# Gated rows of an expert layer in buffers of 384 columns, turned whole and copied out by one ScalarE instruction

## The chip, the cores and the metric

The kernel runs on one core of one Trainium2 chip. The metric is the device time of one execution in microseconds (us); the median of several runs counts. One further execution was taken by the hardware profiler, and all rows below come from that one. Engines are named as the profile names them: PE is TensorE's matmuls, PEld its weight loads, DVE is VectorE, ACT is ScalarE, POOL is GpSimd, SP is the queue that issues most transfers.

## What is computed

A graph-attention layer and a transformer layer with eight routed experts, on 128 graphs of 128 nodes with 128 features. The part that the change touches is the expert layer: each of the 16,384 rows goes to the two experts that its router picks, and each expert is a gated layer with 341 hidden columns.

```python
x = x + gnn(layernorm(x), adj)
x = x + ffn(layernorm(x))

# inside ffn, after attention and router (top 2 of 8 experts):
for e in range(NE):                       # NE = 8, HID = 341
    hh = silu(flat @ w1[e].T) * (flat @ w3[e].T)
    out = out + weights[:, e:e + 1] * (hh @ w2[e].T)
```

## The kernel before, in words

Four graphs form one group, and there are 32 groups. The main loop runs over them with a software pipeline written by hand: in one pass (a body) the engines work on the graph layer of group g (steps G), on the attention of group g-1 (A), on output projection and routing of group g-2 (T) and on a window of eight expert tiles (E for tiles 0 to 6 of this window, F for the last tiles of the window before). The order of these steps on each engine is a written list per engine (ORDER in the middle of the run, FILLING at its start, DRAINING at its end, when only expert tiles are left). Engines meet through semaphores; nothing is reordered at run time. 264 expert tiles of 128 rows are worked off, 33 windows of eight.

One expert tile r goes through these steps, named by their letter in the lists:

- `x`: SP has loaded 128 routed rows into `xt`; PE transposes them (line 1329), ACT copies the result to `xT` (787).
- `u`: PE multiplies `xT` with the expert's w1 (1342) and w3 (1345), 341 columns each. ACT makes the gate `sg` from the first product (781), DVE multiplies it to `hg` (1115).
- `g` on DVE: `hu` = second product times `hg` (1123), 128 rows of 341 columns. There are two buffers `hu`, used in turn.
- `t`: PE transposes `hu` in three pieces of 128, 128 and 85 columns into PSUM bank `m2` (1354). ACT then copies them to `hsT`: the first two pieces by one instruction (793, 128 partitions by 256 columns), the third by another (794, 85 partitions by 128 columns). The second one signals the semaphore `hsT`.
- `d`: PE waits for `hsT` and multiplies the three pieces with w2 into the same bank (1361, six matrix instructions of 128 or 85 rows). DVE weighs the result to `ys` (1133), POOL adds it to the output in memory by an indirect transfer (634).

The list `HC` holds the pieces: offset and width (0, 128), (128, 128), (256, 85). The down projection of a tile reads 85 partitions of the third piece. The step `t` of PE waits for `ys` of the tile before, since product and transposed pieces share a bank; ACT's copy waits until the product that read the same `hsT` buffer two tiles ago is done. DVE writes its constants in a function `constants()` at the start, after the small loads have landed.

```python
def out_h(r):                             # ACT, step t
    act.wait_ge(S["htr"], k8 + r + 1)
    if late(k8, 1) or r >= 2:
        act.wait_ge(S["yp"], k8 + r - 1)
    act.activation(hsT[r % 2][:, 0:2, :].rearrange("p a b -> p (a b)"), hs_p[:, 0:256], ACT.Copy)
    act.activation(hsT[r % 2][0:HC[2][1], 2, :], hs_p[0:HC[2][1], 256:384], ACT.Copy).then_inc(S["hsT"], 1)
```

Of the kernel before, what the change touches and what calls it, by code (L numbers as in the profile page):

```python
# [12 lines left out]
ACT = mybir.ActivationFunctionType  # L13
AX = mybir.AxisListType

B, L, C = 128, 128, 128
# [4 lines left out]
NE, HID = 8, 341  # L21
# [3 lines left out]
HC = [(0, 128), (128, 128), (256, HID - 256)]  # L25
# [273 lines left out]
def gnn_moe_block(nc, x, xt_h, adj, W, WT, att_h, ln1, ln2, wqkv, wo, router,  # L299
                  w1, w3, w2, rope_h, ident_h, causal_h, before_h, small_h, queue_h, pick_h, out):  # L300
    ctx = ExitStack()
    with ctx:  # L302
        def sb(name, shape, dt=F32):
            return ctx.enter_context(nc.sbuf_tensor(name, shape, dt))

        def sem(name):
            return ctx.enter_context(nc.semaphore(name))

        def two(name, shape, dt=F32):
            return [sb(f"{name}{i}", shape, dt) for i in range(2)]  # L310
# [8 lines left out]
        ident = sb("ident", [128, 128])  # L319
# [79 lines left out]

        xt = [sb(f"xt{i}", [128, ROW]) for i in range(RING)]  # L400
        ys = [sb(f"ys{i}", [128, C]) for i in range(RING)]
        xT, sg, hu, hsT = two("xT", [C, 128]), two("sg", [128, HID]), two("hu", [128, HID]), two("hsT", [128, 3, 128])
        hg, ln2h = two("hg", [128, HID]), sb("ln2h", [C, 1])

        bank = [ctx.enter_context(nc.psum_tensor(f"bank{i}", [128, 512], F32)) for i in range(8)]
# [2 lines left out]
        x_p, h1_p, h3_p, hs_p, y_p = m0, m0, m1, m2, m2  # L408
# [12 lines left out]
        S = {n: sem("s_" + n) for n in names}  # L421
# [3 lines left out]
        def late(v, k):  # L425

            return not isinstance(v, int) or v >= k
# [215 lines left out]
        def _(act):  # L643
# [9 lines left out]
            def steps(g, p):  # L653
                a, t, pa = g - 1, g - 2, 1 - p
# [134 lines left out]
                def out_h(r):  # L789
                    act.wait_ge(S["htr"], k8 + r + 1)  # L790
                    if late(k8, 1) or r >= 2:
                        act.wait_ge(S["yp"], k8 + r - 1)
                    act.activation(hsT[r % 2][:, 0:2, :].rearrange("p a b -> p (a b)"), hs_p[:, 0:256], ACT.Copy)  # L793
                    act.activation(hsT[r % 2][0:HC[2][1], 2, :], hs_p[0:HC[2][1], 256:384], ACT.Copy).then_inc(S["hsT"], 1)  # L794

                return {"st": st_, "hN": hN_, "h": h, "v": v, "kk": kk_, "wo": wo_, "f": f_, "lt": lt_, "lg": lg_, "rank": rank, "v1": values1, "v2": values2,
                        "p1": exp1, "s2": exp2, "o1": out1, "o2": out2, "x": out_x, "u": gate, "t": out_h}
# [7 lines left out]
        def _(dve):  # L805
# [12 lines left out]
            def constants():  # L818

                dve.wait_ge(S["ld_c"], 16 * NCONST)  # L820
                dve.memset(onesb[:], 1.0)
                dve.memset(ohb[:, GB, :], 0.0)
                dve.tensor_copy(causal[:], tmp_f[:, 0, :])
                dve.tensor_copy(before[:], tmp_f[:, 1, :])
                dve.tensor_copy(runc[1][:], region0)
                for q in range(2):
                    dve.tensor_scalar(fx[q][:, :, :, C].bitcast(I32), small[:, 3 * NE + 1:NSMALL].rearrange("p (k b) -> p k b", k=2),
                                      float(q * GB * L), None, ALU.add)
                dve.tensor_scalar(ln2h[:], ln2c[:], 0.5, None, ALU.mult)
                dve.memset(dend[:], 0.0)  # L830
                dve.tensor_copy(taken[0][:], queue[:, 0:NE + 1])
                dve.tensor_copy(taken[1][:], queue[:, 0:NE + 1])
                dve.tensor_scalar(projw[:], projw[:], ln1c[:], None, ALU.mult)
                dve.tensor_scalar(rout[:], rout[:], ln2c[:], None, ALU.mult).then_inc(S["prep"], 1)

            def steps(g, p):
                a, t, pa = g - 1, g - 2, 1 - p
# [280 lines left out]
                def gated(r):  # L1118
                    dve.wait_ge(S["h3"], k8 + r + 1)
                    dve.wait_ge(S["hg"], k8 + r + 1)  # L1120
                    if late(k8, 1) or r >= 2:
                        dve.wait_ge(S["htr"], k8 + r - 1)  # L1122
                    dve.tensor_tensor(hu[r % 2][:], h3_p[:, 0:HID], hg[r % 2][:], ALU.mult).then_inc(S["hu"], 1)  # L1123

                def weigh(r):
                    dve.wait_ge(S["yp"], k8 + r + 1)
# [5 lines left out]
                    else:  # L1132
                        dve.tensor_scalar(ys[r][:], y_p[:, 0:C], xt[r][:, C + 1:C + 2], None, ALU.mult).then_inc(S["ys"], 1)  # L1133

                return {"nx": nx, "na": na, "sp": sp_, "z": z_, "wo": wo_, "q": q_, "kk": kk_, "lg": route1, "id": number, "le": scaled, "lw": weights,
                        "rank": route2, "tab": tab, "c": term1, "p1": scores1, "s2": max2, "ot": ot, "rb": rb, "yT": yT_, "u": gate, "g": gated, "d": weigh}

            steps(-1, 1)["nx"]()
            begin()
            constants()  # L1140
            phase1(dve, steps, "dve")


        @block.tensor
        def _(pe):
# [15 lines left out]
            def steps(g, p):  # L1161
                a, t, pa = g - 1, g - 2, 1 - p
# [186 lines left out]
                def turn_h(r):  # L1349
                    pe.wait_ge(S["hu"], k8 + r + 1)  # L1350
                    if late(k8, 1) or r:
                        pe.wait_ge(S["ys"], k8 + r)
                    for c, (o, n) in enumerate(HC):
                        last = pe.transpose(hs_p[0:n, c * 128:(c + 1) * 128], hu[r % 2][:, o:o + n], ident[:])  # L1354
                    last.then_inc(S["htr"], 1)

                def down(r):
                    _, w2_e = held.pop((g, r))
                    pe.wait_ge(S["hsT"], k8 + r + 1)
                    for c, (o, n) in enumerate(HC):  # L1360
                        last = pe.matmul(y_p[:, 0:C], hsT[r % 2][0:n, c, :], w2_e[c],  # L1361
                                         start=c == 0, stop=c == 2)
                    last.then_inc(S["yp"], 1)

                return {"yT": yT_, "ot": ot, "st": st_, "lt": lt_, "hN": hN_, "wo": wo_, "h": h_, "t": turn_h, "q": q_, "k": k_, "f": f_, "lg": lg_,
                        "rank": rank, "p1": term1, "s2": score2, "o1": probs1, "o2": probs2, "v1": values1, "v2": values2,
                        "x": turn_x, "u": up, "d": down}
# [36 lines left out]
```

## Time and profile before

| | us |
|---|---|
| median of 3 runs | 1569.83 (1568.92 to 1570.31) |
| the profiled execution, own time | 1569.04 |
| its span, first to last instruction | 1567.2 |
| PE busy | 1398.8 (89%) |
| DVE busy | 1191.0 (76%) |
| ACT busy | 1090.1 (70%) |
| POOL busy | 943.8 (60%) |

The span is 1.8 us less than the profiled execution's own time; that remainder lies outside the instructions. A duration in the profile runs from an instruction's start to its end, and on one engine the next one may start before the last has ended, so durations of neighbours overlap. In a timeline the starts tell how often an engine can begin a new instruction; "x4" there merges four equal instructions in a row. "[0.71 <-ACT hsT L794]" says that the engine was idle for 0.71 us before the row, and that the ACT instruction of line 794 ended that wait.

### The profile page before, as it was taken

The page shows a single profiled execution, that of the slowest core. Times are in us where ns is not written, and L with a number is a line of the kernel's source. Part 1 is how long each engine was busy: PE and PEld are TensorE (multiplying, and loading weights), DVE is VectorE, ACT ScalarE, POOL GpSimd, SP SyncE. Part 2 cuts the span into 40 slices and gives each one's busy share as a digit, 9 for nine tenths or more (in the row PEclk, how much of TensorE's full clock was granted, in tenths as well). Part 3 has the DMA queues.
Part 4 walks back from the last instruction along what each step waited for, and adds up shares of the span by engine and source line. Part 5 has one row for each costly group of instructions (what it writes and reads, how often), then busy time and mean ns, then how long its engine had stood idle before and what let it go on. Part 6 is the DMA issues. An engine that isn't in the chain of part 4 may idle for free. (4 is left out here: it accounts for less than half of the span.)

```text
span 1567.2 us, 38948 instructions
## 1 busy us (share of the span) xinstructions
PE 1398.8 (89%) x10646; PEld 1001.1 (64%) x10646; DVE 1191.0 (76%) x3952; ACT 1090.1 (70%) x4326; POOL 943.8 (60%) x848
## 2 busy tenths in 40 slices
PE   5677888999999999999999999999999999888785
PEld 3455666667667666666776666666666767665453
DVE  4457788878888888888888888888888887874432
ACT  4566667777887777777777878777777778754331
POOL 1134467666666766766666766766666667566333
PEclk9666999999999999999999999999999999999887
DMA  6011233333333333333333333333332332223221
GB/s 176 14 40 43 54 67 67 59 66 64 61 65 57 69 69 69 68 65 59 67 67 68 60 67 55 69 71 67 67 66 59 64 68 44 50 54 61 40 33 20
DMA packets 175634, 95.98 MB, mean 61 GB/s; under 512 B 33173, under 2 KB 171069, under 8 KB 175165
## 3 DMA queue, kind: packets, MB, share of 16 engines
q0 software_dynamic: 46208, 34.51, 15.9%
q1 hardware_dynamic: 128253, 58.79, 14.4%
q8 instruction: 91, 1.49, 0.4%
q14 instruction: 122, 1.00, 0.2%
q10 hardware_dynamic: 960, 0.20, 0.1%
HBM read 41.65 MB, written 43.40 MB: 54 GB/s over the span
## 5 line engine op out<-in xcount | busy, mean ns | idle before, releaser
L634 POOL DMA_INDIRECT out<-ys,xt x264 | 421.4, 1596 | 283.1 <-DMA out<-ys,xt 199.3
L618 POOL DMA_INDIRECT routed<-fx,slot x256 | 266.4, 1041 | 138.1 <-DVE fx L1034 70.8
L1361 PE MATMUL bank<-w_s,hsT 128*128 (+1 forms) x1584 | 240.8, 289 | 26.3 <-ACT hsT L794 26.3
L1361 PEld LDWEIGHTS bank<-w_s,hsT 128*128 128x128 f32 (+1 forms) x1584 | 204.3, 195 | 69.8 <-ACT hsT L794 56.0
L1342 PE MATMUL bank<-w_s,xT 128*128 x528 | 211.8, 483 | 16.8 <-issue 11.3
L730 ACT ACTIVATE p<-ub,nm 128x128 f32<-128x128 f32 x512 | 198.7, 397 | 7.0 <-DVE nm L937 5.9
L1345 PE MATMUL bank<-w_s,xT 128*128 x528 | 200.0, 461 | 1.4 <-DVE hu L1123 1.4
L1115 DVE SCALAR_TENSOR_TENSOR hg<-sg,bank 128x341 f32<-128x341 f32 x264 | 133.6, 506 | 84.3 <-ACT sg L781 84.3
L781 ACT ACTIVATE sg<-bank,xt 128x341 f32<-128x341 f32 x264 | 146.0, 553 | 71.4 <-PE bank L1342 65.3
L741 ACT ACTIVATE p<-bank,nm 128x128 f32<-128x128 f32 x512 | 180.8, 372 | 7.9 <-DVE nm L943 6.3
L1158 PE MATMUL bank<-ident,p 128*128 128x128 f32 x1024 | 167.2, 290 | 13.0 <-ACT yU L767 4.9
L787 ACT ACTIVATE xT<-bank 128x128 f32<-128x128 f32 x264 | 72.7, 275 | 151.2 <-PE bank L1329 150.4
L1354 PE MATMUL bank<-ident,hu 128*128 128x128 f32 (+1 forms) x792 | 136.6, 282 | 25.0 <-DVE ys L1133 9.5
L793 ACT ACTIVATE hsT<-bank 128x256 f32<-128x256 f32 x264 | 103.3, 391 | 70.8 <-PE bank L1354 70.6
L1354 PEld LDWEIGHTS bank<-ident,hu 128*128 128x128 f32 (+1 forms) x792 | 94.8, 146 | 78.9 <-issue 43.1
L1123 DVE TENSOR_TENSOR hu<-bank,hg 128x341 f32<-128x341 f32 x264 | 134.2, 508 | 10.2 <-issue 0.9
L1158 PEld LDWEIGHTS bank<-ident,p 128*128 128x128 f32 x1024 | 119.8, 148 | 30.8 <-issue 15.1
L1345 PEld LDWEIGHTS bank<-w_s,xT 128*128 128x128 f32 x528 | 102.5, 195 | 56.7 <-DVE hu L1123 4.4
L1133 DVE TENSOR_SCALAR ys<-bank,xt 128x128 f32<-128x128 f32 x248 | 86.0, 347 | 48.9 <-PE bank L1361 40.6
L943 DVE TENSOR_REDUCE nm<-bank 128x4 f32<-128x512 f32 x128 | 87.3, 686 | 45.8 <-PE bank L1255 45.7
L741 ACT ACTIVATION_READ_ACCUMULATOR p<-bank,nm 128x1 f32 x512 | 108.5, 212 | 0.0
L924 DVE COPY tb<-bank 128x512 f32<-128x512 f32 x128 | 87.7, 685 | 22.6 <-PE bank L1237 21.8
(174 smaller groups left out, 3005.7 us busy)
## 6 DMA issues: line engine op xcount, KB each, us to landing
xt<-routed SPq DMA_DIRECT2D x264, 65.5 KB, 1.9
xT_in<-in_xt SPq DMA_DIRECT2D x32, 256.0 KB, 3.0
xs<-in_x SPq DMA_DIRECT2D x32, 256.0 KB
fx<-fx SPq DMA_DIRECT2D x32, 256.0 KB, 2.7
out<-bs SPq DMA_DIRECT2D x32, 256.0 KB
out<-ys,xt POOLq DMA_INDIRECT x264
routed<-fx,slot POOLq DMA_INDIRECT x256
w_s<-in_w SPq DMA_DIRECT2D x2, 1364.0 KB
```

The lines of the kernel that those rows point to most:

```text
L618: pool.indirect_dma_start(routed, bass.IndirectOffsetOnAxis(slot[p][:, i:i + 1], 0), fx[p][:, i // GB, i % GB, :], None).then_inc(S[f"sc{p ...
L634: pool.indirect_dma_start(out_rows, bass.IndirectOffsetOnAxis(xt[r][:, C:C + 1].bitcast(I32), 0), ys[r][:], None, compute_op=ALU.add, **bo ...
L730: last = act.activation(p1[j % 2][:, h, :], ub[j % 2][:, h, :], ACT.Exp, bias=nm1[:, j, h:h + 1], accum_out=sum1[:, j, h:h + 1])
L741: last = act.activation(p2[j % 2][:, h, :], score_p[j % 2][:, h * L:(h + 1) * L], ACT.Exp, bias=nm2[:, j, h:h + 1], accum_out=sum2[:, j, h ...
L781: act.activation(sg[r % 2][:], h1_p[:, 0:HID], ACT.Tanh, scale=xt[r][:, C + 2:C + 3]).then_inc(S["sg"], 1)
L1115: dve.scalar_tensor_tensor(out=hg[r % 2][:], in0=sg[r % 2][:], scalar=1.0, in1=h1_p[:, 0:HID], op0=ALU.add, op1=ALU.mult).then_inc(S["hg"], 1)
L1123: dve.tensor_tensor(hu[r % 2][:], h3_p[:, 0:HID], hg[r % 2][:], ALU.mult).then_inc(S["hu"], 1)
L1158: last = pe.transpose(ps[:, j * 128:(j + 1) * 128], src[:, j, 0:128], ident[:])
L1342: pe.matmul(h1_p[:, 0:HID], xT[q][:], w1_e, start=True, stop=True).then_inc(S["h1"], 1)
L1345: pe.matmul(h3_p[:, 0:HID], xT[q][:], w3_e, start=True, stop=True).then_inc(S["h3"], 1)
L1354: last = pe.transpose(hs_p[0:n, c * 128:(c + 1) * 128], hu[r % 2][:, o:o + n], ident[:])
L1361: last = pe.matmul(y_p[:, 0:C], hsT[r % 2][0:n, c, :], w2_e[c], start=c == 0, stop=c == 2)
```

## The change

`hu` gets 384 columns in place of 341. DVE clears columns 341 to 383 of both buffers once, at the start; the product is still written to the first 341. PE transposes three full pieces of 128 columns, so that the bank holds 128 partitions by 384 columns, the last 43 partitions of the third piece being zeros. ACT copies them by one instruction of 384 columns, which signals `hsT`. The down projection is as before. The order of steps on every engine, the waits and the semaphores stay.

```diff
-        xT, sg, hu, hsT = two("xT", [C, 128]), two("sg", [128, HID]), two("hu", [128, HID]), two("hsT", [128, 3, 128])
+        xT, sg, hu, hsT = two("xT", [C, 128]), two("sg", [128, HID]), two("hu", [128, 3 * 128]), two("hsT", [128, 3, 128])
...
-                    act.activation(hsT[r % 2][:, 0:2, :].rearrange("p a b -> p (a b)"), hs_p[:, 0:256], ACT.Copy)
-                    act.activation(hsT[r % 2][0:HC[2][1], 2, :], hs_p[0:HC[2][1], 256:384], ACT.Copy).then_inc(S["hsT"], 1)
+                    act.activation(hsT[r % 2][:].rearrange("p a b -> p (a b)"), hs_p[:, 0:384], ACT.Copy).then_inc(S["hsT"], 1)
...
+                for q in range(2):
+                    dve.memset(hu[q][:, HID:3 * 128], 0.0)
...
-                    dve.tensor_tensor(hu[r % 2][:], h3_p[:, 0:HID], hg[r % 2][:], ALU.mult).then_inc(S["hu"], 1)
+                    dve.tensor_tensor(hu[r % 2][:, 0:HID], h3_p[:, 0:HID], hg[r % 2][:], ALU.mult).then_inc(S["hu"], 1)
...
-                        last = pe.transpose(hs_p[0:n, c * 128:(c + 1) * 128], hu[r % 2][:, o:o + n], ident[:])
+                        last = pe.transpose(hs_p[:, c * 128:(c + 1) * 128], hu[r % 2][:, o:o + 128], ident[:])
```

## Rows read from the trace of the kernel before

**Rows 1.** The page's head: span, busy time of each engine.

```profile
span 1567.2 us, 38948 instructions
...
PE 1398.8 (89%) x10646; PEld 1001.1 (64%) x10646; DVE 1191.0 (76%) x3952; ACT 1090.1 (70%) x4326; POOL 943.8 (60%) x848
```

**Rows 2.** Busy time in one body: stretch, its length, each engine, granted clock, DMA.

```profile
940.24:982.51 42.27, 40.70 (x331) 29.57 (x330) 36.24 (x122) 33.24 (x134) 29.29 (x27) 1.00 0.33 65
```

**Rows 3.** Groups by form, ACT's copies from PSUM: count, busy us, mean ns, idle before.

```profile
L793 ACT ACTIVATE hsT<-bank 128x256 f32<-128x256 f32 x264 | 103.3, 391 | 70.8 <-PE bank L1354 70.6
...
L755 ACT ACTIVATE pT<-bank 128x512 f32<-128x512 f32 x128 | 77.3, 604 | 23.2 <-PE bank L1158 20.7
...
L794 ACT ACTIVATE hsT<-bank 85x128 f32<-85x128 f32 x264 | 72.2, 273 | 0.0
```

**Rows 4.** Timeline, ACT, around 805 us: start, duration, instruction, idle before.

```profile
805.11 0.61 ACT L755 ACTIVATE pT<-bank 128x512 f32<-128x512 f32 x1
...
805.58 0.40 ACT L793 ACTIVATE hsT<-bank 128x256 f32<-128x256 f32 x1
...
805.85 0.28 ACT L794 ACTIVATE hsT<-bank 85x128 f32<-85x128 f32 x1
...
806.00 0.29 ACT L787 ACTIVATE xT<-bank 128x128 f32<-128x128 f32 x1
```

**Rows 5.** Who waited for whom, whole span: us in total, times, longest.

```profile
PEld bank L1361 <- ACT hsT L794: 56.0, 96, 1.7
...
PE bank L1361 <- ACT hsT L794: 26.3, 39, 1.5
...
PE bank L1329 <- DMA xt<-routed: 6.7, 11, 1.6
```

**Rows 6.** The same from 250 to 1320 us.

```profile
PEld bank L1361 <- ACT hsT L794: 42.1, 73, 1.4
...
PE bank L1361 <- ACT hsT L794: 17.7, 25, 0.8
```

**Rows 7.** The same from 1340 us to the end.

```profile
PE bank L1361 <- ACT hsT L794: 8.5, 13, 1.5
```

**Rows 8.** Timeline, PE, four stretches of one body, 953 to 982 us.

```profile
954.50 0.94 PE L1361 MATMUL bank<-w_s,hsT 128*128 x6 [0.71 <-ACT hsT L794]
...
960.99 0.27 PE L1329 MATMUL bank<-ident,xt 128*128 128x128 f32 x1
961.14 0.94 PE L1361 MATMUL bank<-w_s,hsT 128*128 x6
...
973.52 0.43 PE L1277 MATMUL bank<-pT,hE 128*32 128x128 f32 x8
973.88 0.93 PE L1361 MATMUL bank<-w_s,hsT 128*128 x6
...
975.35 0.52 PE L1354 MATMUL bank<-ident,hu 128*128 128x128 f32 x3
...
976.43 0.43 PE L1283 MATMUL bank<-pT,qkv 128*32 128x128 f32 x8
976.81 0.71 PE L1361 MATMUL bank<-w_s,hsT 128*128 x4
...
980.17 0.63 PE L1158 MATMUL bank<-ident,p 128*128 128x128 f32 x4
980.80 0.94 PE L1361 MATMUL bank<-w_s,hsT 128*128 x6
```

**Rows 9.** Groups by form, PE's weight loads for transposes and for a 32-column product.

```profile
L1354 PEld LDWEIGHTS bank<-ident,hu 128*128 128x128 f32 x528 | 61.9, 141 | 78.9 <-issue 43.1 <-DVE hu L1123 12.6
...
L1354 PEld LDWEIGHTS bank<-ident,hu 128*85 128x85 f32 x264 | 41.1, 156 | 0.0
...
L1277 PEld LDWEIGHTS bank<-pT,hE 128*32 128x32 f32 x1024 | 21.3, 112 | 35.7 <-issue 13.4 <-ACT pT L749 12.7
```

**Rows 10.** Timeline, DVE, at the start of the run.

```profile
9.51 0.17 DVE L821 MEMSET onesb<- 128x128 bf16 x1 [0.86 <-DMA pick_f<-in_pick_h]
...
14.12 0.19 DVE L868 CAST parts<-hE 128x32 bf16<-128x32 f32 x1 [3.32 <-ACT hE L676]
```

## The prediction

> **What bounds the kernel now.** I read the page's head first: PE is busy for 89% of the span, ACT for 70% [rows 1]. Those are means over start, middle and end, so the next view is one body in the middle, 42.27 us long: PE 40.70 us, ACT 33.24, DVE 36.24, granted clock 1.00, the upper of the two levels [rows 2]. PE is busy for 96% of that body, so PE sets the pace, and what ACT saves counts only where PE stands still for ACT. That is the first thing to see: the change takes work from an engine that has 9 us to spare in a body, and the gain hangs on the places where PE waits for `hsT`.
>
> Second, what the two copies cost. The groups by form give 391 ns for the copy of 256 columns and 273 ns for that of 128 (85 partitions) [rows 3], together 664 ns, 175.5 us over 264 tiles. A reader who expects one copy of 384 columns at about (391 + 604) / 2 = 498 ns would book 166 ns a tile, 44 us in all. The timeline says otherwise, for neighbours on ACT overlap: a copy of 512 columns starts at 805.11 and the next instruction at 805.58, that of 256 at 805.58 and the next at 805.85, that of 128 at 805.85 and the next at 806.00 [rows 4]. So ACT is taken for 0.47, 0.27 and 0.15 us by 512, 256 and 128 columns: a straight line of about 0.05 us plus 0.83 us per 1000 columns. The number of columns is the same before and after, 384, and what goes is one fixed part.
>
> **The price of the edit on ACT.** The pair takes 0.27 + 0.15 = 0.42 us of ACT, one copy of 384 columns 0.05 + 0.32 = 0.37: 0.05 us less. For who waits, the time from the first copy's start to the signal counts: 0.27 + 0.28 = 0.55 us in rows 4, against 0.50 for the single copy, interpolated between 391 and 604 ns: again 0.05 us. No row shows 384 columns. It lies between 256 (0.27) and 512 (0.47) columns, which would make the gain 0.15 or -0.05 us a tile; I take 0.05, since the three rows that there are lie on a line, and keep 0.15 for the lower end of the range.
>
> The Trainium skill, page "ScalarE: Activation LUTs", section "What ACT_TABLE_LOAD costs", gives 186 ns plus 0.833 ns per column for such an instruction and an overlap of about 93 ns with the next, so by the page each dropped instruction is worth 93 ns in place of my 50; the same sum as below would then give about 7 us and 1563. The slope agrees with rows 4; the fixed part there is 50 ns, and I stay with the rows.
>
> **Where PE collects it.** Over the span, PE's weight loads waited 96 times for the second copy, and its matmuls were seen idle for it 39 times, 26.3 us [rows 5]; other tiles find `hsT` ready. From 250 to 1320 us it is 73 and 25 times [rows 6], in a stretch of 25 bodies of some 42.8 us: about three waits a body, one of them long. The timeline of one body shows the places [rows 8]:
>
> - At 954.50 (tile 7 of the window before) PE has been idle for 0.71 us. ACT comes late there, with the copies as the last link. Gain 0.05.
> - At 961.14 the down product starts 0.15 us after the transpose before it, where transposes follow each other at 0.11: a wait of 0.04, hidden below PE's modelled ends. Gain 0.04, the whole wait.
> - At 976.81 it starts 0.38 us after the group of eight small products before it. At 973.88, where `hsT` was ready long before, the same distance is 0.36. So 0.02 at most is a wait; I take 0.01.
> - At 980.80 four transposes began at 980.17 with 0.63 us in all; the last of them began near 980.51, and the next instruction could have begun at 980.62. The wait is 0.18, the gain 0.05.
>
> Sum: 0.15 us a body. The steps on all engines keep their order, the pattern repeats with the bodies, and I count 26 of them: 3.9 us. What follows moves with PE: DVE's `ys` and the next transposes wait for this product, and ACT's later copies wait for PE. At the end, from 1340 us on, PE is seen idle 13 times for `hsT` [rows 7], with 1.5 us at the longest [rows 5]; at 0.05 each that is 0.65 us, of which I take half, as the last tiles follow each other through the transfers to the output. Total: 3.9 + 0.3 = 4.2 us.
>
> **The rest of the edit.** The two memsets of 128 by 43 columns are at most as long as the memset of 128 by 128, 0.17 us; DVE then idles for 3.32 us until ACT's `hE` [rows 10]. That idle time hides both; without it they would cost 0.3 us once. DVE's product still writes 341 columns. The third transpose on PE streams the identity as before, 128 columns, and fills 128 output partitions for 85; what changes is its weight load, 128 columns for 85. I cost it at nothing: the load of 85 columns took 156 ns, that of 128 columns 141 [rows 9], and three pieces with a short one last 0.52 us, four full transposes 0.63 [rows 8], so (0.52 - 0.27) / 2 = 0.12 and (0.63 - 0.29) / 3 = 0.11 us from one to the next: the short piece saves nothing today. What hides the load is the transpose ahead of it. The down product reads 85 partitions as now.
>
> The sum is made against the profiled execution: 1569.04 - 4.2 = 1564.8 us. The median of the runs is 0.8 us higher, so the forecast is 1565.6 us, 0.27% less. A measurement of this kernel can tell about 0.2% (3.1 us) from no change.
>
> **The rivals.**
>
> *Every tile pays.* If ACT's queue were what all bodies hang on, each of 264 tiles would give its 0.05 us: 13.2 us, 1556.6 us. For it: ACT's copies are in-order and an earlier copy pulls in everything behind it. Against it: ACT itself idled before 70.6 us of these copies, for PE's transposes [rows 3], and PE is at 96% [rows 2]. The busy sum of 44 us (1526 us) would need copies that never overlap, which rows 4 exclude. Chance 0.07.
>
> *Given back.* PE comes to its next wait earlier and stands there longer. The candidate is the load of a window's first rows: PE's transpose of `xt` waited 11 times for the transfer, 6.7 us [rows 5]. If what ends that wait doesn't come earlier together with PE, the bodies that wait there give their 0.15 us back; with all of them 3.9 us go and 1569.5 us remain. For it: the wait, about 0.6 us each, is longer than the gain of a body. Against it: the transfer is issued behind a step that itself waits for PE's work in the same body, so it should come earlier too, and it is seen in fewer than half of the bodies. Chance 0.23.
>
> *The third weight load costs PE.* If PE's step from piece to piece is set by the columns of the load, 43 more columns lengthen 264 transposes on the very engine that sets the pace. Price from rows 9: (141 - 112) / 96 = 0.3 ns per column from the loads of 32 and 128 columns, 13 ns a tile, 3.4 us: that eats most of the gain, 1569.0 us. To end slower, the step must lengthen by more than 4.2 us / 264 = 16 ns. If the load went wholly by its columns, 141 / 128 = 1.1 ns each [rows 9], it would be 47 ns a tile and 12.5 us, which with the gain makes 1578.1 us. Against it: the short piece takes no less today [rows 8, 9]. Chance of ending slower by it 0.10.
>
> The Trainium skill, page "TensorE: Matmul & The Clock Gate", section "LDWEIGHTS (loading the stationary operand)", puts a load at its number of columns over 1.2 per ns, 36 ns for 43 columns, 9.5 us in all and 1575.1 us, which speaks against this change. The trace does not bear it out: its load of 85 columns is the longer one [rows 9].
>
> That the change doesn't do what it says can be left aside: copies of 512 columns run as one instruction already [rows 3], and the new one has 384.
>
> **How the numbers follow.** Forecast 0.60, every tile pays 0.07, given back 0.23, slower by the load 0.10. Inside the forecast the transfer of the first rows can land a little earlier or later in a body, by some tenths of a us in a third of the bodies, so I hold 4.2 us good to about 1.5 us, nine times in ten. The range's lower end is the price of 0.15 us a copy: 0.15 + 0.04 + 0.01 + 0.15 = 0.35 a body, 9.1 us in 26: 1560.7 us, with the end 1560.5. Its upper end is given back and a little of the load's cost, 1570.5 us. Outside are a gain at every tile and a full price of the load, 0.17 together. Of the forecast's 0.60, 0.53 end more than 3.1 us faster; with every tile that is 0.60 faster. The 0.07 left and the 0.23 make 0.30 the same, and 0.10 are slower.
>
> **What the next profile would show.** One ACT group of 128 by 384 columns, 264 times, mean near 500 ns, busy sum of ACT down by some 40 us, though the time falls by a tenth of that. The step from its start to the next on ACT 0.37 us. In a body the waits before the down product at the same four places, each 0.05 us shorter or gone; the body 0.15 us shorter. PE's weight loads for the third piece near 141 ns and the step from piece to piece still 0.11: if it is 0.14, the load costs. The waits of PE for the transfer into `xt` as many and as long as now: if they grow by 4 us, the gain was given back. The prediction is wrong if the body does not get shorter by 0.1 to 0.2 us, or if tiles that never waited for `hsT` turn out to matter.

## The result and the profile after

The changed kernel takes 1555.68 us, the median of 12 runs (1547.55 to 1563.70). The kernel before, run beside it, took 1570.70 (12 runs, 1558.09 to 1572.45). The ratio is 0.9915, with a 95% interval of 0.9886 to 0.9945: 13 us less, of which the interval leaves 9 to 18. The forecast was 4.2 us less, and the time lies below the range. One run of the kernel before, beside the first four experiments below, took 1660.82 us at a granted clock of 0.825 and is left out of every number.

First the page's head of the changed kernel, against [rows 1]:

```profile
span 1545.7 us, 38686 instructions
...
PE 1376.8 (89%) x10646; PEld 985.9 (64%) x10646; DVE 1189.2 (77%) x3954; ACT 1081.6 (70%) x4062; POOL 943.2 (61%) x848
```

The span is 21.5 us shorter in this execution, the fastest of the twelve (1547.55 us), and ACT's busy sum only 8.5 us. Now the groups by form (count, busy us, mean ns, idle before), against [rows 3] and [rows 9]:

```profile
L793 ACT ACTIVATE hsT<-bank 128x384 f32<-128x384 f32 x264 | 131.9, 499 | 68.9 <-PE bank L1355 67.1 <-issue 1.7
...
L1355 PEld LDWEIGHTS bank<-ident,hu 128*128 128x128 f32 x792 | 90.6, 141 | 79.6 <-issue 42.3 <-DVE hu L1124 13.8
```

One copy of 499 ns stands where two of 391 and 273 stood, 44 us of busy time less for these copies alone. The third weight load is now one of 792 at 141 ns. The timeline of ACT shows what the copy really holds (start, duration, instruction), against [rows 4]:

```profile
793.55 0.61 ACT L755 ACTIVATE pT<-bank 128x512 f32<-128x512 f32 x1
794.03 0.51 ACT L793 ACTIVATE hsT<-bank 128x384 f32<-128x384 f32 x1
794.40 0.31 ACT L787 ACTIVATE xT<-bank 128x128 f32<-128x128 f32 x1
```

From its start to the next start is 0.37 us, where the pair took 0.42. Third, who waited for whom: the whole span, then 250 to 1310.36 us, then 1310.36 us to the end (us, times, longest), against [rows 5 to 7]:

```profile
PEld bank L1362 <- ACT hsT L793: 49.9, 88, 1.4
...
PE bank L1362 <- ACT hsT L793: 23.6, 36, 1.2
...
PE bank L1330 <- DMA xt<-routed: 8.5, 14, 1.4
...
PEld bank L1362 <- ACT hsT L793: 40.1, 75, 1.2
...
PE bank L1362 <- ACT hsT L793: 17.1, 25, 0.7
...
PE bank L1362 <- ACT hsT L793: 6.5, 11, 1.2
```

PE's waits for `hsT` are nearly as many as before and a little shorter. Last, PE's timeline at the four places of one body that the forecast named, against [rows 8]:

```profile
942.41 0.94 PE L1362 MATMUL bank<-w_s,hsT 128*128 x6 [0.68 <-ACT hsT L793]
...
949.32 0.27 PE L1330 MATMUL bank<-ident,xt 128*128 128x128 f32 x1
949.43 0.92 PE L1362 MATMUL bank<-w_s,hsT 128*128 x6
...
964.71 0.42 PE L1284 MATMUL bank<-pT,qkv 128*32 128x128 f32 x8
965.07 0.93 PE L1362 MATMUL bank<-w_s,hsT 128*128 x6
...
968.43 0.63 PE L1159 MATMUL bank<-ident,p 128*128 128x128 f32 x4
969.00 0.93 PE L1362 MATMUL bank<-w_s,hsT 128*128 x6
```

Idle 0.68 in place of 0.71; a step of 0.11 in place of 0.15; 0.36 in place of 0.38; 0.57 in place of 0.63. That is 0.15 us a body, the amount forecast, at the places forecast. One body read to 0.01 us could be chance, but the medians of the same four steps over bodies 8 to 30 say the same: 0.03, 0.03, 0.02 and 0.05 us less. So the steps of the middle went as the prediction said, and some 9 us came from elsewhere.

Bodies are counted from 0 here, each from its first product of `wh` and `xT_in` to the next one's; "body 8" is the one that begins at 339.26 us before and at 330.49 after. The busy times by stretch show where the two executions part (stretch, its length, PE, weight loads, DVE, ACT, POOL, granted clock, DMA). Before: start, body 8, and the end from body 31 on.

```profile
0.00:162.17 162.17, 111.82 (x717) 74.37 (x717) 89.08 (x292) 91.08 (x346) 45.40 (x61) 0.74 0.26 70
...
339.26:385.06 45.80, 42.27 (x331) 30.85 (x330) 36.46 (x122) 33.33 (x134) 29.09 (x27) 0.96 0.32 62
...
1327.94:1567.20 239.26, 184.15 (x1078) 128.48 (x1074) 119.96 (x371) 102.65 (x369) 119.84 (x94) 0.91 0.27 43
```

The same of the changed kernel:

```profile
0.00:153.40 153.40, 102.67 (x717) 67.42 (x717) 88.18 (x294) 90.60 (x346) 44.48 (x61) 0.82 0.28 74
...
330.49:372.66 42.17, 40.63 (x332) 29.51 (x330) 36.31 (x122) 33.05 (x126) 29.26 (x27) 1.00 0.36 66
...
1310.36:1545.70 235.34, 177.69 (x1078) 123.96 (x1074) 120.10 (x371) 100.56 (x319) 119.57 (x94) 0.94 0.27 43
```

8.8 us went in the start, 3.6 in body 8, 3.9 at the end, which leaves 5.2 for all the rest. In the start and at the end the granted clock differs too, so the first question was whether a clock that varies by itself made the gain.

### The profile page after: what moved, and what is told of

It reads as the page before. It is cut to its first block and busy times, and to the rows that moved or that the text cites. A ratio compares the mean times of both kernels' runs of the same rounds, so it can differ in the third digit from the quotient of the medians.

```text
span 1545.7 us, 38686 instructions
## 1 busy us (share of the span) xinstructions
PE 1376.8 (89%) x10646; PEld 985.9 (64%) x10646; DVE 1189.2 (77%) x3954; ACT 1081.6 (70%) x4062; POOL 943.2 (61%) x848
## 3 DMA queue, kind: packets, MB, share of 16 engines
q8 instruction: 91, 1.49, 0.4%
## 5 line engine op out<-in xcount | busy, mean ns | idle before, releaser
L1362 PE MATMUL bank<-w_s,hsT 128*128 (+1 forms) x1584 | 237.8, 286 | 23.7 <-ACT hsT L793 23.6
L1362 PEld LDWEIGHTS bank<-w_s,hsT 128*128 128x128 f32 (+1 forms) x1584 | 202.4, 193 | 63.0 <-ACT hsT L793 49.9
L1343 PE MATMUL bank<-w_s,xT 128*128 x528 | 208.7, 477 | 17.6 <-issue 12.1
L1346 PE MATMUL bank<-w_s,xT 128*128 x528 | 197.3, 456 | 1.1 <-DVE hu L1124 1.1
L793 ACT ACTIVATE hsT<-bank 128x384 f32<-128x384 f32 x264 | 131.9, 499 | 68.9 <-PE bank L1355 67.1
L1159 PE MATMUL bank<-ident,p 128*128 128x128 f32 x1024 | 165.3, 287 | 12.4 <-ACT yU L767 4.3
L1355 PE MATMUL bank<-ident,hu 128*128 128x128 f32 x792 | 136.2, 281 | 26.3 <-DVE hu L1124 10.1
L1355 PEld LDWEIGHTS bank<-ident,hu 128*128 128x128 f32 x792 | 90.6, 141 | 79.6 <-issue 42.3
L1346 PEld LDWEIGHTS bank<-w_s,xT 128*128 128x128 f32 x528 | 101.0, 192 | 54.9 <-DVE hu L1124 3.6
L944 DVE TENSOR_REDUCE nm<-bank 128x4 f32<-128x512 f32 x128 | 87.4, 687 | 42.3 <-PE bank L1256 42.1
L1343 PEld LDWEIGHTS bank<-w_s,xT 128*128 128x128 f32 x528 | 80.1, 192 | 37.6 <-issue 21.5
```

Source lines behind the costliest of these rows:

```text
L1159: last = pe.transpose(ps[:, j * 128:(j + 1) * 128], src[:, j, 0:128], ident[:])
L1343: pe.matmul(h1_p[:, 0:HID], xT[q][:], w1_e, start=True, stop=True).then_inc(S["h1"], 1)
L1346: pe.matmul(h3_p[:, 0:HID], xT[q][:], w3_e, start=True, stop=True).then_inc(S["h3"], 1)
L1355: last = pe.transpose(hs_p[:, c * 128:(c + 1) * 128], hu[r % 2][:, o:o + 128], ident[:])
```

## The experiments

One kernel's time varies from run to run: the kernel before took 1560 to 1573 us in the 12 runs of e1_before_again. The parts of the change are named **start** (VectorE's added instructions), **middle** (one copy in the bodies before the draining ones) and **end** (one copy in the draining bodies). Differences in us are of means, to the runs of the kernel before beside each group of experiments, with twice their standard error; the ratio is estimated in another way, so the two columns need not agree to the last 0.2%. "Body 8", "shortest" (of bodies 8 to 30) and "end" are from the one profile of each kernel.

| label | start, middle, end | ratio and 95% interval | difference | body 8 | shortest | end |
|---|---|---|---|---|---|---|
| e1_before_again | - - - | 1.0008 (0.9985, 1.0031) | +2.1 ± 3.0 | 45.7 | 42.26 | 237.9 |
| e15_two_nops | - - - | 0.9990 (0.9972, 1.0008) | -1.9 ± 2.1 | 45.8 | 42.22 | 237.4 |
| e2_buffers_only | S - - | 0.9980 (0.9957, 1.0002) | -3.4 ± 2.3 | 42.8 | 42.24 | 239.8 |
| e9_memsets_only | S - - | 0.9935 (0.9909, 0.9960) | -7.7 ± 4.2 | 43.4 | 42.22 | 238.7 |
| e16_middle_only | - M - | 0.9968 (0.9943, 0.9993) | -5.2 ± 3.1 | 44.1 | 42.05 | 237.1 |
| e12_one_copy_at_end | S - E | 0.9949 (0.9925, 0.9974) | -8.1 ± 3.3 | 43.0 | 42.21 | 235.2 |
| e11_two_copies_at_end | S M - | 0.9912 (0.9882, 0.9942) | -12.4 ± 4.1 | 42.2 | 42.07 | 237.8 |
| e10_cleared_by_pool | - M E | 0.9955 (0.9934, 0.9977) | -6.9 ± 2.8 | 45.8 | 42.13 | 235.9 |
| e3_copy_only | S M E | 0.9930 (0.9906, 0.9954) | -11.7 ± 3.2 | 42.2 | 42.06 | 235.8 |
| changed kernel | S M E | 0.9915 (0.9886, 0.9945) | -13.3 ± 4.6 | 42.2 | 41.91 | 235.4 |

(The changed kernel's difference is its ratio on 1570 us.)

**The kernel before once more.** It shows what a comparison can tell when nothing is changed.

> The kernel before, unchanged, as a control with the granted clock of every run beside its time. Clock theory (one copy is worth about 4 us by itself, and the rest of the 13 us is TensorE's granted clock in the filling stretch, about 40 to 165 us, which differs from one execution to the next): the times of single runs go with their granted clock, near 1570 us at 0.957 and below 1560 us where it is 0.965 or more; the ratio to the kernel before is 1. Copy theory (one copy is worth all of it): times within 2 us of 1570 whatever the clock.

1570.48 us, ratio 1.0008. The times went with the granted clock: two runs at 0.966 took 1559.73 and 1562.64 us, ten at 0.957 to 0.961 took 1566 to 1573. Body 8 took 45.7 us again, with the same wait: not an accident of one execution.

**Parts of the edit by themselves.** The wide buffers and the memsets at VectorE's start, with two copies and the short third piece as before:

```diff
-xT, sg, hu, hsT = two("xT", [C, 128]), two("sg", [128, HID]), two("hu", [128, HID]), two("hsT", [128, 3, 128])
+xT, sg, hu, hsT = two("xT", [C, 128]), two("sg", [128, HID]), two("hu", [128, 3 * 128]), two("hsT", [128, 3, 128])
...
+for q in range(2):
+    dve.memset(hu[q][:, HID:3 * 128], 0.0)
```

> Only the buffers of 384 columns and the two memsets at the start; two copies and a third piece of 85 columns as before. Start theory (the edit at the start of the run, two memsets and moved buffers, is what shifts the clock of the filling stretch): about 9 us faster than before, around 1560 us, with the waits before the down product of a body unchanged at 0.03, 0.16 and 0.88 us. Copy theory: no change, 1570 us. Clock theory without the start: no change on average, single runs anywhere from 1555 to 1572 us.

The one copy, with the buffers and pieces as before (the 43 columns are cleared once in the PSUM bank):

```diff
-act.activation(hsT[r % 2][:, 0:2, :].rearrange("p a b -> p (a b)"), hs_p[:, 0:256], ACT.Copy)
-act.activation(hsT[r % 2][0:HC[2][1], 2, :], hs_p[0:HC[2][1], 256:384], ACT.Copy).then_inc(S["hsT"], 1)
+act.activation(hsT[r % 2][:].rearrange("p a b -> p (a b)"), hs_p[:, 0:384], ACT.Copy).then_inc(S["hsT"], 1)
...
+dve.memset(m2[:, 256:384], 0.0)
```

> Only the single copy of 384 columns; buffers of 341 columns, a third piece of 85 columns, and the 128 columns of the bank cleared once at the start, so that the copy reads defined values. Copy theory: 13 us faster, as the whole change. Clock theory: the waits in a body as in the changed kernel (0.00, 0.105, 0.85 us), worth about 4 us at an equal clock. If the third full piece on PE were worth something, these waits or the step between pieces would differ from the changed kernel's.

The changed kernel with three copies, of 128 columns each:

```diff
-act.activation(hsT[r % 2][:].rearrange("p a b -> p (a b)"), hs_p[:, 0:384], ACT.Copy).then_inc(S["hsT"], 1)
+for c in range(3):
+    last = act.activation(hsT[r % 2][:, c, :], hs_p[:, c * 128:(c + 1) * 128], ACT.Copy)
+last.then_inc(S["hsT"], 1)
```

> The changed kernel with three copies of 128 columns in place of one: per tile two fixed parts of 0.05 us more on ScalarE than the change has, and one more than before. All theories of ScalarE's price: the short wait of a body goes from 0 to about 0.07 us, the middle one from 0.105 to about 0.19, the long one from 0.85 to about 0.92, some 0.25 us a body more than the changed kernel, 6 to 8 us in all at an equal clock. Copy theory, scaled from 13 us for one part less: 26 us slower than the changed kernel, about 1582 us. Start theory: the filling stretch as in the changed kernel, so about 1562 us.

The buffers alone gave 3.4 us with the waits before the down products as before. The one copy, with the short third piece (and one memset on VectorE, which counts further below), gave the whole gain: 1556.83 us, 0.9930. So the third piece's 43 more columns cost nothing that shows. Three copies gave 1570.40 us, ratio 1.0005 (0.9980 to 1.0030), 5.1 ± 3.5 us more than two copies in the same buffers: each copy more lengthens the waits. Who waited in that kernel:

```profile
PEld bank L1364 <- ACT hsT L794: 67.7, 122, 1.6
...
PE bank L1364 <- ACT hsT L794: 29.0, 37, 1.4
```

These are 67.7 and 29.0 us with three copies, 56.0 and 26.3 with two [rows 5], 49.9 and 23.6 with one. From two copies to three the four steps of a body grew by 0.09, 0.07, 0.09 and 0.07 us (medians over bodies 8 to 30), 0.32 in all, and the shortest body from 42.26 to 42.66 us. So the mechanism of the forecast holds in both directions. The sizes differ: a copy more costs twice what a copy less gives back (0.14), and at two of the four places the kernel before showed only 0.04 and 0.02 us of wait to give. But some 9 us were left unexplained, and the buffers alone had gained something, which no term of the forecast allows.

**First theory: the clock of the start.** In the profiles the start was shorter by 8.8 us at a higher granted clock. I gave PE products whose results nobody reads (in the first four bodies, then also in the draining ones), in both kernels, to make the clock alike.

```diff
+if name == "pe" and isinstance(g, int):
+    for _ in range(FILL.get(g, 0)):
+        spin(eng, m0)
+    if g > NG:
+        for _ in range(DRAIN):
+            spin(eng, g0)
```

> The kernel before with matmuls into an unused bank behind every step of TensorE in the first four bodies (three each in bodies 0 and 1, two in 2 and 3), whose results nobody reads. Clock theory: the half-speed time of the first 165 us, 83 us in the profile of before, falls to less than 30 us, the filling stretch takes 145 to 155 us in place of 162, and the runs of one kernel lie within 6 us of each other in place of 16: near 1557 us. If the filling stretch is not paced by TensorE's clock, it gets longer by the added matmuls and the time rises to 1575 us or more.

> The changed kernel with the same added matmuls. With the filling stretch alike in both kernels, the difference to the kernel before with them is the edit's own worth. Pace theory (only the waits of a body that the trace shows, 0.135 us in each of 26 bodies, and 0.05 us at each late tile): 4 to 5 us less. Copy theory (one copy is worth the whole difference by itself): 8 to 13 us less.

> The kernel before with the added matmuls at the start and one behind every step of TensorE in the last bodies, which hold expert tiles alone. Clock theory: the 44 us at half speed behind 1328 us fall below 15 us and the end takes 2 to 6 us less than without them, against 0.2 us for each added matmul that lies on the chain of a tile. If the chain between engines sets the end, it gets longer by 5 us or more.

> The changed kernel with added matmuls at start and end. If the shorter end of the changed kernel (235 us against 239) comes from its clock, the two kernels' ends now differ by less than 1 us; if it comes from the copies themselves, by 3 us or more.

The theory of the start fell. With the extra products in the start, the kernel before took 1566.61 us and the changed one 1554.88: 11.2 ± 4.2 us between the means, as without them. With products at the end too, 1567.98 and 1557.94, 9.9 ± 2.7. The start of the profiles belongs to the execution, not to the kernel: it was 162.2 and 161.7 us in two profiles of the kernel before, 151.0 in the kernel with two empty instructions, whose trace has the same instructions, and 161.3 in a version of the changed one. The four also answered for the end: with the granted clock there at 0.96 and 0.97, the ends were 240.8 and 240.1 us, 0.6 us apart. By the mark set above (less than 1 us) the shorter end of the changed kernel's profile goes with its clock. And body 8 took 44.6 and 44.0 us in the two versions of before and 42.2 in both of after.

**Second theory: the two memsets.** Body 8 stood apart in every kernel whose VectorE starts as before. The next four take the change apart by place; the last diff is against the one above it.

```diff
+for q in range(2):
+    dve.memset(ys[q][:, 0:3 * 128 - HID], 0.0)
```

> The kernel before with two memsets of 43 columns more on VectorE at its start, into buffers that are overwritten before they are read; the copies, the buffers of the gated rows and the pieces stay as they were. If the start edit alone shifts VectorE's stream against the row loads: about 1564 us (4 below the kernel before, as the run with the wide buffers and two copies showed), PE's stall of 2.2 us in body 8 gone (body 8 about 42.5 us in place of 45.7), the waits before the down products as before (0.03, 0.16 and 0.88 us), the end from body 31's G.h about 239 us. If the time comes from the copies alone: no change, within 2 us, and body 8 still 45 to 46 us.

```diff
-    dve.memset(hu[q][:, HID:3 * 128], 0.0)
...
+    pool.memset(hu[q][:, HID:3 * 128], 0.0)
```

> The changed kernel with the 43 columns cleared on GpSimd in place of VectorE, so VectorE's instructions stand as in the kernel before. If VectorE's start edit is a part of the gain: body 8 is back at 44 to 46 us, and the time 8 us below the kernel before (about 1560). If the copy alone makes it all: as the changed kernel, 12 us below (about 1556), and body 8 about 42.2 us. In both the waits before the down products are 0.00, 0.11 and 0.85 us and the end about 235.5 us.

```diff
+if isinstance(g, int) and g >= NG:
+    act.activation(hsT[r % 2][:, 0:2, :].rearrange("p a b -> p (a b)"), hs_p[:, 0:256], ACT.Copy)
+    act.activation(hsT[r % 2][0:HC[2][1], 2, :], hs_p[0:HC[2][1], 256:384], ACT.Copy).then_inc(S["hsT"], 1)
+else:
...
```

> The changed kernel with two copies again in the bodies that drain at the end, one copy in all others. If the end is a term of its own (less time at half clock there with one copy): the end from body 31's G.h is about 239 us in place of 235.5, and the time about 4 us above the changed kernel (8 below the kernel before). If only the copies' own length counts there: 0.7 us above the changed kernel, the end about 236 us.

```diff
-if isinstance(g, int) and g >= NG:
+if not (isinstance(g, int) and g >= NG):
```

> The changed kernel with one copy only in the bodies that drain at the end, two copies in all others. If the end is a term of its own: the end about 235.5 us, the waits in the middle as in the kernel before (0.03, 0.16 and 0.88 us), and the time 8 us below the kernel before (4 of the start, 4 of the end). If the end follows only the copies' own length: the end about 238.5 us and the time about 5 us below the kernel before.

Two memsets into a buffer that is overwritten before it is read made the kernel before faster, by a ratio of 0.9935 or by 7.7 ± 4.2 us of the means. With the same clearing done by GpSimd the changed kernel gains 6.9 ± 2.8 us in place of 13.3 ± 4.6. What these two memsets write has no reader, so their gain must come from what they do to the instructions behind them. The end is less clear: without its single copies (e11_two_copies_at_end) the gain was not smaller, against the 4 us that I expected, and with them beside the memsets (e12_one_copy_at_end) it was 8.1 ± 3.3, hardly more than the memsets alone.

How two memsets at the start reach body 8, 330 us later, can be read along one chain. The timeline of DVE in the kernel before, at the turn of bodies 7 and 8 (start, duration, instruction, idle before):

```profile
331.86 0.50 DVE L1115 SCALAR_TENSOR_TENSOR hg<-sg,bank 128x341 f32<-128x341 f32 x1
332.80 0.51 DVE L1123 TENSOR_TENSOR hu<-bank,hg 128x341 f32<-128x341 f32 x1 [0.44 <-issue]
...
334.11 0.69 DVE L953 TENSOR_TENSOR og<-bank,ri 128x512 f32<-128x512 f32 x1
...
342.01 0.87 DVE L844 BATCH_NORM_STATS2 st_g<-xs 128x6 f32<-128x128 f32 x4 [1.85 <-DMA xs<-in_x]
```

POOL, SP and PE in the same stretch:

```profile
334.89 1.26 POOL L607 TENSOR_TENSOR x<-xs,og 128x512 f32<-128x512 f32 x1 [2.84 <-DVE og L953]
...
336.61 0.50 SPq L488 DMA_DIRECT2D xs<-in_x  x1
...
344.88 0.26 PE L1179 MATMUL bank<-identb,parts 128*96 128x128 bf16 x1 [2.04 <-DVE parts L874]
...
346.83 1.60 PE L1361 MATMUL bank<-w_s,hsT 128*128 x6
```

And the same of e9_memsets_only, DVE, POOL and SP:

```profile
331.66 0.51 DVE L1117 SCALAR_TENSOR_TENSOR hg<-sg,bank 128x341 f32<-128x341 f32 x1
332.26 0.51 DVE L1125 TENSOR_TENSOR hu<-bank,hg 128x341 f32<-128x341 f32 x1
...
333.57 0.69 DVE L955 TENSOR_TENSOR og<-bank,ri 128x512 f32<-128x512 f32 x1
...
339.85 0.86 DVE L846 BATCH_NORM_STATS2 st_g<-xs 128x6 f32<-128x128 f32 x4
...
334.35 1.26 POOL L607 TENSOR_TENSOR x<-xs,og 128x512 f32<-128x512 f32 x1 [2.65 <-DVE og L955]
...
336.07 0.50 SPq L488 DMA_DIRECT2D xs<-in_x  x1
```

In the kernel before DVE stands still for 0.44 us ahead of `hu` with nothing to wait for that the profile shows ("issue"): `hu` comes 0.94 us after `hg`, not 0.60. What follows is later by the same 0.34: `og`, POOL's sum, which is the last to read `xs`, and SP's load of the next rows into it. That load then takes 5.40 us to DVE's first use (336.61 to 342.01), where it takes at most 3.78 in the other kernel (336.07 to 339.85, without a wait). DVE is 1.85 us late, PE stands for 2.04 us, and the six products at 346.83 take 1.60 us, against 0.94 in [rows 8]: the granted clock was 0.50 between 346 and 348 us. A third of a us on VectorE became 2.4 us of body 8 against this kernel, and 3.6 against the changed one.

The hole stands at the same instruction, DVE's 759th, in all eight kernels whose VectorE has no memset more, and not before this product in the ten that have one or two. In body 8 DVE waits for `xs` for 0.56 to 1.97 us in seven of the eight (not in the one with its loads exchanged, below) and in none of the ten. The seven take 44.0 to 45.8 us there, the eighth 43.2, the ten 42.1 to 43.4. In other bodies rows come late in kernels of both kinds, by up to 1.6 us; body 8 is the one place where it goes with the hole.

**Breaking the chain.** Three more kernels of this theory, and the missing row of the table. The loads exchanged, in the kernel before and in the changed one:

```diff
-sp.dma_start(xT_in[q][:], xt_h[bass.ds(n * GB, GB)].rearrange("b c l -> c b l")).then_inc(S[f"xtl{q}"], 16)
 sp.dma_start(xs[q][:], x[bass.ds(n * GB, GB)].rearrange("b l c -> l b c")).then_inc(S[f"xl{q}"], 16)
+sp.dma_start(xT_in[q][:], xt_h[bass.ds(n * GB, GB)].rearrange("b c l -> c b l")).then_inc(S[f"xtl{q}"], 16)
```

> The kernel before with two loads of SyncE in the other order: the rows of x, which VectorE reads 3 to 4 us later, before their transposed copy, which TensorE reads 40 us later. If VectorE's shift gained its time through the late landing of these rows in body 8: they land about 1 us earlier in every body, PE's stall of 2.0 us before the products of the parts in body 8 is gone (body 8 about 42.5 us in place of 45.8), and the time is 4 to 6 us below the kernel before; the waits before the down products as before. If the late rows are not what body 8 loses: body 8 at 45 to 46 us still, and the time within 2 us of the kernel before.

> The changed kernel with the same two loads exchanged. Its body 8 has no late rows, so by the theory of the late rows the exchange gives less here than in the kernel before: 0 to 3 us (the waits of 0.2 to 0.9 us that VectorE has for rows in bodies 14, 20 and 26), so about 1553 to 1556, and 6 to 8 us below the kernel before with its loads exchanged (the copy's part alone). By the rival (the start edit gains elsewhere): 12 us below the kernel before with its loads exchanged.

Two instructions that do nothing, after the same line where the memsets stand:

```diff
+dve.nop()
+dve.nop()
```

> The kernel before with two empty instructions on VectorE at the start, which write nothing. If only the place of VectorE's later instructions in its stream counts (a hole of 0.44 us ahead of the gated product at the end of body 7, 0.87 us before 8 KB of code arrive, moves by two instructions): that hole is gone, as with the two memsets, the gated product comes 0.60 us after the one before it in place of 0.94, the load of body 9's rows is issued 0.33 us earlier, body 8 takes 42.5 to 43.5 us, and the time is 4 to 5 us below the kernel before. If the memsets' own work or the buffers mattered: hole, body 8 and time as in the kernel before.

And the clearing by GpSimd with two copies at the end:

> The changed kernel with the 43 columns cleared on GpSimd and two copies again in the bodies that drain at the end: only the copies of the steady bodies are left of the change. By the sum of three parts: waits before the down products 0.00, 0.11 and 0.85 us, body 8 at 44 to 46 us, the end 237 to 240 us, and the time 4 us below the kernel before. If the copies of the middle carry more than their waits: 8 us or more below it.

With the rows loaded first, DVE and PE of the kernel before show this at the same place:

```profile
331.04 0.52 DVE L1123 TENSOR_TENSOR hu<-bank,hg 128x341 f32<-128x341 f32 x1 [0.44 <-issue]
...
338.30 0.86 DVE L844 BATCH_NORM_STATS2 st_g<-xs 128x6 f32<-128x128 f32 x4
...
341.17 0.26 PE L1179 MATMUL bank<-identb,parts 128*96 128x128 bf16 x1
```

The hole is there, but the rows are in time, and PE waits for nothing. The time fell to 1559.49 us, ratio 0.9971 (0.9950 to 0.9992), the means by 5.3 ± 2.4 us, with two copies and no memset. In the changed kernel the exchange gave 1551.09 us, 0.9924 (0.9895 to 0.9953): the same gain over the kernel before as without it (12.1 ± 2.8 us by the means), and 6.8 ± 2.9 us below the other kernel with its loads exchanged. So the exchange and the memsets do not add up: with the rows in time, the memsets have no gain left that shows, and 6.8 us is the value of the copies. A gain of the exchange in every body would have come on top. The two empty instructions missed their aim: DVE's count in the page is 3952 as before, no instruction of theirs stands in the trace, and the hole and body 8 (45.8 us) stayed, at -1.9 ± 2.1 us. I take this kernel for the one before under another name. Whether the place in the stream is enough, or it takes an instruction that does work, stays open by it. The middle alone gave -5.2 ± 3.1.

**The sum.** A sum of three parts, fitted by least squares to the table's ten differences and to the two pairs with extra products, gives start -4.9 ± 1.6, middle -5.1 ± 2.1, end -1.6 ± 2.4 and together -11.6 ± 1.4 us. (Rows of one group share their runs of the kernel before, so the errors are somewhat too small.) Every row has its fitted value within its own error, but e2_buffers_only and e9_memsets_only, which should be alike, lie 4.3 us apart, so the start is known to no better than that. For the end the profiles say a little more: the stretch is 236.6 to 239.8 us with two copies (nine kernels without extra products there, mean 238.2) and 234.3 to 237.2 with one (six, 235.6), 2.6 us apart. PE's waits for `hsT` in it are 7.1 to 8.5 us in the nine and 6.5 to 6.7 in the six, 1.0 us apart in the mean; the rest seems to go with the granted clock (0.91 to 0.95 in the nine, 0.94 to 0.95 in the six), for with the clock alike the ends were 0.6 us apart.

## Why the prediction was wrong

**The price of the copy: right.** 0.05 us less from start to next start (0.42 to 0.37), a mean of 499 ns where 498 lay between the neighbours. The Trainium skill, page "ScalarE: Activation LUTs", section "What ACT_TABLE_LOAD costs", lets back-to-back instructions overlap by about 93 ns. Here the copy of 384 columns lasted 499 ns and the next one began after 371, an overlap of 128, and a dropped instruction gave back 50.

**ACT's busy sum: wrong.** Some 40 us less were forecast for the next profile, 8.5 came. The groups' sum fell by 43.6 us, but an engine's busy time counts two overlapping instructions once, so 264 times 0.05 us, 13 us, was the most that it could show. The prediction had the overlap in its own rows and did not carry it to this line; no term of the time hangs on it.

**Where PE collects it: right.** 0.15 us a body at the four places; the shortest bodies went from 42.21 to 42.26 us (kernels with two copies in the middle) to 41.91 to 42.13 (with one). 3.9 us were forecast for 26 bodies, 5.1 ± 2.1 measured. A part may come from elsewhere: body 28, where PE waits for `xt`, took 42.8 to 46.1 us in the nine profiles with two copies in the middle and 42.1 to 43.6 in the eight with one. No experiment followed that up.

**The third weight load: right.** 141 ns, as the others, and the step from piece to piece stayed at 0.11 us. The kernel that leaves the short piece has the same time within the error (0.9930 and 0.9915). The slower rival didn't come.

**The step that failed: "The two memsets ... That idle time hides both", costed at nothing.** They do cost nothing where they stand: DVE still idles for 3.25 us behind them. But the sum had no line for what two instructions more on VectorE do to everything behind them, and this was worth -4.9 ± 1.6 us, nearly as much as the copies. Body 8 makes 2.4 to 3.6 us of that in the profiles compared above; for the rest no place is shown. The loss stood in the trace of before: the 0.44 us of "issue" at 332.80, DVE's 1.85 us for `xs`, body 8 with 45.80 us beside a neighbour of 42.85. That the memsets would end it could not be read there. I read one body of the middle and took the pattern for all. A body 3 us longer than its neighbours holds a wait which a small shift may end.

**The end: too small.** 0.3 us was forecast, by halving 0.05 for each of 13 waits. PE's waits fell by 1.0 us in the mean, and the stretch by 0.6 us with the clock alike, by 2.6 to 3.9 in the other profiles. The granted clock in it was 0.91 before and 0.94 after, and I had no term for that; whether the single copies raise it stays open. By time the end's part is -1.6 ± 2.4, so its size stays open too.

**The rivals.** "Every tile pays" had a time near the measured one (1556.6) and is still wrong: ACT still idled 67.1 us for PE's transposes before these copies, the steps at four places make 0.14 us of the middle's gain in a body, and the copies alone gave 5 to 7 us, not 13. "Given back" had its sign: PE's waits for the first rows grew from 6.7 to 8.5 us in all, 1.8 us, but the kernel before once more had 11.8, and 4.7 to 11.8 us were seen over the experiments, so this is the run's.

**The range.** It was made of prices of the copy and the load only, from 0 to 0.35 us a body. That the program has places which a shift of a third of a us turns into 2.4 to 3.6 belongs into a range as a case of its own, of either sign: a shift can open such a place as well as close one.

## What to carry to other kernels

Before costing an edit at nothing because it is hidden, list the bodies of the trace by length and look up what the longest wait for. Here one of them waited for a load that landed just too late, and two instructions added far ahead of it closed the gap. A change's gain should be split by running its harmless part alone; here that part (two memsets of dead columns) was worth nearly as much as the part that the change was for. And where two loads are issued together, try the one first that is needed first: exchanging two lines gave 5.3 ± 2.4 us in the kernel before without touching the work, though nothing more in the changed one, whose rows were in time.

## What the hardware showed that I had not expected

The hole of 0.44 us on VectorE came back at the same instruction in eight kernels (0.44 each time), with another of 0.44 at the 2711th, and both were gone with one or two memsets more. A hole costs little by itself: behind the second one, at the end of body 23, no rows are late, and body 24 takes 42.3 to 42.5 us in the eight kernels. The trace has a transfer of instructions near it: of a queue "instruction" (q14), 8 KB start 0.67 to 0.92 us after the late `hu` in all eight. For the late rows there is another: in the kernel before, this row of the DMA queues between 338.9 and 340.1 us, while the rows were on their way:

```profile
q8 instruction: 1, 0.02, 5.5%
```

That is one packet of 16 KB, which took 1.06 us, 2.4 us after the load's issue. In the changed kernel the same packet came 3.5 us after it. Over the sixteen kernels with the loads in their old order the times go together in the same way: where it came 2.2 to 2.7 us after the issue (six), the rows took 5.0 to 5.4 us to DVE's first use; where 2.8 us or later (nine), 3.7 to 3.9; in the last it came after 0.4 us, and the rows took 4.1. The Trainium skill, page "Runtime: NRT & Kernel Launch", section "Instruction fetch mechanics", says that an engine's code comes in blocks of 16 KB through a queue of its own and that crossing into a new block is mostly hidden. The trace agrees with the blocks of this queue (91 packets, 1.49 MB), but the packet next to the hole is one of 8 KB. If the hole is a crossing of that kind, 0.44 us of it were not hidden here. That these packets make the hole and hold up the rows was only argued from their times: no run moved them alone. What the runs show is that the hole is gone with the memsets, that the late rows of body 8 go with the hole, and that with the rows loaded first the memsets gain nothing more that shows.

The clock, too, has a part in some of the losses: after the stall of 2.04 us the products ran at the lower of the two levels for a while (granted clock 0.50 from 346 to 348 us, 1.60 us for six that take 0.94). Of the seven kernels with late rows, four have a clock of 0.96 in body 8 and take 45.7 to 45.8 us, three have 1.00 and take 44.0 to 44.6, one of them after the same stall of 2.06 us. In the start the clock was granted at 0.74 or 0.82 over the same work. With the start's clock made alike by the extra products, the difference between the kernels stayed what it was.
